# A transformer block on eight cores: quantisation moved between the matmul groups, and second buffers in the scan

## What was changed

Three things are changed. In p3 the gate buffers get two slots, chosen by the chunk, and the one strided copy into ecols becomes sixteen copies of one column. In p5 the transposing DMAs are issued in four groups of 16, each after the four tiles that it reads, rather than all after the last tile. In p78 the tiles of the next segment are listed after the groups m = 2, 5, 8 and 11 of the present one, and their scale row after m = 13; the tiles of segment 0 come first, as they did.

```diff
-            epos_all = E3(nc.sbuf_tensor("epos_all", [128, D], BF16))
-            eneg_all = E3(nc.sbuf_tensor("eneg_all", [128, D], BF16))
-            ecols = E3(nc.sbuf_tensor("ecols", [128, HN], F32))
-            qg_all = E3(nc.sbuf_tensor("qg_all", [128, D], BF16))
+            epos_b = E3(nc.sbuf_tensor("epos_b", [128, 2 * D], BF16))
+            eneg_b = E3(nc.sbuf_tensor("eneg_b", [128, 2 * D], BF16))
+            ecols_b = E3(nc.sbuf_tensor("ecols_b", [128, 2 * HN], F32))
+            qg_b = E3(nc.sbuf_tensor("qg_b", [128, 2 * D], BF16))
             s_tmp = E3(nc.sbuf_tensor("s_tmp", [128, 128], F32))
-            kh_all = E3(nc.sbuf_tensor("kh_all", [128, D], BF16))
-            kt_all = E3(nc.sbuf_tensor("kt_all", [128, D], BF16))
+            kh_b = E3(nc.sbuf_tensor("kh_b", [128, 2 * D], BF16))
+            kt_b = E3(nc.sbuf_tensor("kt_b", [128, 2 * D], BF16))
             a_bf = E3(nc.sbuf_tensor("a_bf", [128, 2 * 512], BF16))
...
-                kb.guard_wait("vector", ("ktall",))
+                kb.guard_wait("vector", ("ktall", sl))
                 v_ktall = d("vector", lambda e, sl=sl: e.tensor_tensor(
-                    kt_all[:, :], ktc[:, sl * D:(sl + 1) * D],
+                    kt_b[:, sl * D:(sl + 1) * D], ktc[:, sl * D:(sl + 1) * D],
                     en_tm[:, sl * D:(sl + 1) * D], OP.mult), "V")
 
...
                 kb.wait("vector", "A", kb.cnt["A"])
-                kb.guard_wait("vector", ("ecols",))
-                vext = d("vector", lambda e: e.tensor_copy(
-                    ecols[:, :],
-                    hap(epos_all, 127, [[D, 128], [128, HN], [1, 1]])), "V")
+                kb.guard_wait("vector", ("ecols", sl))
+                for hh in range(HN):
+                    vext = d("vector", lambda e, sl=sl, hh=hh: e.tensor_copy(
+                        ecols_b[:, sl * HN + hh:sl * HN + hh + 1],
+                        epos_b[:, sl * D + 128 * hh + 127:sl * D + 128 * hh + 128]),
+                        "V" if hh == HN - 1 else None)
 
                 kb.dwait("vector", v_q)
                 kb.dwait("vector", v_k)
-                kb.guard_wait("vector", ("qgall",))
+                kb.guard_wait("vector", ("qgall", sl))
                 d("vector", lambda e, sl=sl: e.tensor_tensor(
-                    qg_all[:, :], qc[:, sl * D:(sl + 1) * D], epos_all[:, :], OP.mult), "V")
-                kb.guard_wait("vector", ("khall",))
+                    qg_b[:, sl * D:(sl + 1) * D], qc[:, sl * D:(sl + 1) * D],
+                    epos_b[:, sl * D:(sl + 1) * D], OP.mult), "V")
+                kb.guard_wait("vector", ("khall", sl))
                 d("vector", lambda e, sl=sl: e.tensor_tensor(
-                    kh_all[:, :], kcb[:, sl * D:(sl + 1) * D], eneg_all[:, :], OP.mult), "V")
+                    kh_b[:, sl * D:(sl + 1) * D], kcb[:, sl * D:(sl + 1) * D],
+                    eneg_b[:, sl * D:(sl + 1) * D], OP.mult), "V")
                 v_gates = kb.cnt["V"]
-                kb.guard_set(("ecols",), "V", v_gates)
-                kb.guard_set(("eall", 0), "V", v_gates)
-                kb.guard_set(("eall", 1), "V", v_gates)
-
...
-                kb.guard_set(("ktall",), "T", vT_end)
-                kb.guard_set(("qgall",), "T", vT_end)
-                kb.guard_set(("khall",), "T", vT_end)
+                kb.guard_set(("ktall", sl), "T", vT_end)
+                kb.guard_set(("qgall", sl), "T", vT_end)
+                kb.guard_set(("khall", sl), "T", vT_end)
+                kb.guard_set(("ecols", sl), "T", vT_end)
+                kb.guard_set(("eall", 0, sl), "V", v_gates)
+                kb.guard_add(("eall", 0, sl), "T", vT_end)
+                kb.guard_set(("eall", 1, sl), "V", v_gates)
+                kb.guard_add(("eall", 1, sl), "T", vT_end)
...
                 kb.guard_set(("h2qs", sl), *vsq)
-
-            kb.wait("sync", "D_h2q0", kb.cnt.get("D_h2q0", 0))
-            kb.wait("sync", "D_h2q1", kb.cnt.get("D_h2q1", 0))
-            fb_last = {}
-            for m in range(ND):
-                for j in range(4):
-                    vfb = kb.dma("sync",
-                                 h2qfm[:, m * T + 512 * j:m * T + 512 * (j + 1)],
-                                 hap(sp_h2q, (512 * j) * D + 128 * m, [[D, 512], [1, 128]]),
-                                 f"fb{(m * 4 + j) % 4}", transpose=True)
-                    fb_last[(m * 4 + j) % 4] = vfb
+                if tt % 4 == 3:
+                    j = tt // 4
+                    kb.wait("sync", "D_h2q0", kb.cnt.get("D_h2q0", 0))
+                    kb.wait("sync", "D_h2q1", kb.cnt.get("D_h2q1", 0))
+                    for m in range(ND):
+                        vfb = kb.dma("sync",
+                                     h2qfm[:, m * T + 512 * j:m * T + 512 * (j + 1)],
+                                     hap(sp_h2q, (512 * j) * D + 128 * m, [[D, 512], [1, 128]]),
+                                     f"fb{m % 4}", transpose=True)
+                        fb_last[m % 4] = vfb
             kb.guards[("h2qfm",)] = list(fb_last.values())
...
                 kb.guard_add(("gut",), *vsp)
-                return vsp
-
-            for seg in range(NQ):
-                sp_last = {}
-                for tt in range(4 * seg, 4 * seg + 4):
-                    v_ = p7_tile(tt)
-                    sp_last[v_[0]] = v_
+                sp7[tt // 4][vsp[0]] = vsp
+
+            def xs2_prep(seg):
                 kb.wait("tensor", "V", kb.cnt["V"])
                 kb.guard_wait("tensor", ("bank", 5))
                 vtr = d("tensor", lambda e, seg=seg: e.transpose(
@@ -1368,6 +1372,8 @@
                     stg_f[0:4, 0:128], ps[5][0:4, 0:128]), "V")
                 kb.guard_set(("bank", 5), "V", vev)
                 kb.wait("sync", "V", vev)
+                for v_ in gq_last.values():
+                    kb.dwait("sync", v_)
                 vdm = kb.dma("sync",
                              xs2row[:, 512 * seg:512 * (seg + 1)]
                              .rearrange("o (r c) -> o r c", c=128),
@@ -1378,23 +1384,33 @@
                     xs2row[:, 512 * seg:512 * (seg + 1)],
                     xs2row[:, 512 * seg:512 * (seg + 1)],
                     ws_row[:, 2:3], None, OP.mult), "V")
-
-                kb.dwait("sync", vdm)
-                for v_ in sp_last.values():
+                xs2v[seg] = vxr
+                xs2dma[seg] = vdm
+
+            sp7 = [dict() for _ in range(NQ)]
+            xs2v = {}
+            xs2dma = {}
+            gq_last = {}
+            for tt in range(4):
+                p7_tile(tt)
+            xs2_prep(0)
+
+            for seg in range(NQ):
+                kb.dwait("sync", xs2dma[seg])
+                for v_ in sp7[seg].values():
                     kb.dwait("sync", v_)
                 kb.guard_wait("sync", ("guqf",))
-                vlast = {}
                 for ic in range(NIC):
-                    vlast[ic % 4] = kb.dma("sync",
-                                           guqf[:, ic * 512:(ic + 1) * 512],
-                                           hap(sp_guq, (512 * seg) * II + 128 * ic,
-                                               [[II, 512], [1, 128]]),
-                                           f"gq{ic % 4}", transpose=True)
+                    gq_last[ic % 4] = kb.dma("sync",
+                                             guqf[:, ic * 512:(ic + 1) * 512],
+                                             hap(sp_guq, (512 * seg) * II + 128 * ic,
+                                                 [[II, 512], [1, 128]]),
+                                             f"gq{ic % 4}", transpose=True)
                 kb.guard_wait("sync", ("x1qb",))
                 vx1 = kb.dma("sync", x1qb[:, :].rearrange("p (m t) -> p m t", t=512),
                              hap(sp_x1, 512 * seg, [[T, 128], [128 * T, ND], [1, 512]]),
                              "x1q")
-                kb.wait("tensor", "V", vxr)
+                kb.wait("tensor", "V", xs2v[seg])
                 kb.guard_wait("tensor", ("bank", 5))
                 vb3 = d("tensor", lambda e, seg=seg: e.matmul(
                     ps[5][:, 0:512], onesrow[:, 0:128],
@@ -1413,7 +1429,7 @@
                                      [[128, 128], [128 * 128, NIC], [1, 128]]),
                                  f"wdb{msl}")
                     bank = m % 2
-                    for v_ in vlast.values():
+                    for v_ in gq_last.values():
                         kb.dwait("tensor", v_)
                     kb.dwait("tensor", vwd)
                     kb.guard_wait("tensor", ("bank", bank))
@@ -1442,6 +1458,11 @@
                                 hap(y_fm, (128 * m) * T + 512 * seg, [[T, 128], [1, 512]]),
                                 out8[:, 512 * msl:512 * (msl + 1)], f"y{m % 4}")
                     kb.guard_set(("out8", msl), *vy)
+                    if seg + 1 < NQ:
+                        if m in (2, 5, 8, 11):
```

(36 more changed lines are left out.)

## The computation

```python
# attention, for each head, over chunks in order; G = cumsum(log_sigmoid(gk) / 16)
o = (Q * scale * exp(G)) @ S + tril(Qh @ Kh.T) @ V
S = S * exp(G_last) + Kw.T @ V
# feed-forward
def _quant_act(x):
    s = max(abs(x), axis=-1) / 127 + EPS
    return clip(round(x / s), -128, 127), s
def _qlinear(x, w):
    wq, ws = _quant_weight(w)      # round(w / mean|w|) in {-1, 0, 1}
    xq, xs = _quant_act(x)
    return (xq @ wq.T) * xs * ws
y = _qlinear(silu(_qlinear(x, w_gate)) * _qlinear(x, w_up), w_down)
```

## Baseline

| | |
|---|---|
| time, median of 2 runs | 8072.94 us (8072.23 to 8073.65) |
| profiled execution, its own time | 8062.28 us |
| its span, slowest core | 8060.7 us (cores 7985.5 to 8060.7) |
| TensorE matmul busy | 4750.2 us (59%) |
| VectorE busy | 2769.1 us (34%) |
| ScalarE busy | 940.1 us (12%) |
| chain that ended last | PE 33%, DMA 26%, DVE 21%, issue 7%, SPq 6% |

### One profiled run, no edit

One profiled execution on the slowest core, in us unless ns is written; L12 is line 12 of the kernel. 1 busy time (PEld: TensorE's weight loads), 2 busy tenths in 40 slices (PEclk: granted clock), 3 DMA queues, 4 the chain that ended last, 5 costly groups with the idle time before them and its releaser, 6 DMA issues.

```text
span 8060.7 us, 64025 instructions; the slowest of 8 cores (7985.5 to 8060.7 us)
## 1 busy us (share of the span) xinstructions
PE 4750.2 (59%) x20619; PEld 2113.5 (26%) x21006; DVE 2769.1 (34%) x4544; ACT 940.1 (12%) x1051; POOL 506.7 (6%) x592
## 2 busy tenths in 40 slices
PE   4441688568873333446005999999999082643719
PEld 1130233223321111112002444444444031221304
DVE  0036111001113444243524666666664303031121
ACT  0022122222233222101000000000000000000000
POOL 1100000000000000000000000000000010110101
PEclk6555889889985555678557999999999596876859
DMA  8933666555533222432234555555553454544545
GB/s 118 132 105 136 152 174 186 146 149 174 177 128 83 74 73 74 105 108 80 65 81 114 138 140 141 139 140 139 138 139 101 134 165 145 151 146 142 171 125 157
DMA packets 884574, 1044.62 MB, mean 130 GB/s; under 512 B 564722, under 2 KB 744963, under 8 KB 859667
## 3 DMA queue, kind: packets, MB, share of 16 engines
q0 software_dynamic: 179408, 436.36, 24.4%
q1 hardware_dynamic: 691012, 402.80, 17.3%
q10 hardware_dynamic: 13824, 201.33, 6.6%
HBM read 881.08 MB, written 209.72 MB: 135 GB/s over the span
## 4 chain that ended last, share of the span: by engine, by line
PE 33%; DMA 26%; DVE 21%; issue 7%; SPq 6%; ACT 3%; another core or an unknown queue 3%; DVEq 1%; ACTq 0%; POOLq 0%; POOL 0%
PE ps L492 13%; PE ps L1421 10%; DMA wf<-wuT 7%; SPq L98 6%; DMA wf<-wgT 4%; DMA wmbuf<-wmod 3%; PE ps L925 3%; DVE tf32c L1234 2%; DMA wsb<-wuT 2%; DVE i32c L1237 2%; PE ps L1259 2%; DMA gut<-sp_gu 2%; PE ps L1268 1%; DVE tf32g L1339 1%
## 5 line engine op out<-in xcount | busy, mean ns | idle before, releaser
L1259 PE MATMUL ps<-wqgbf,h2qfm 128*128 128x512 bf16 x4014 | 955.1, 390 | 608.8 <-DVE wqubf L1239 604.1
L1421 PE MATMUL ps<-guqf,wdb 128*128 128x512 bf16 x4014 | 891.0, 382 | 341.7 <-DMA guqf<-sp_guq 331.7
L1268 PE MATMUL ps<-wqubf,h2qfm 128*128 128x512 bf16 x4014 | 919.9, 379 | 4.3
L492 PE MATMUL ps<-h_all,wbuf 128*128 128x512 bf16 x3010 | 689.6, 390 | 289.1 <-ACT stg L501 117.8
L1259 PEld LDWEIGHTS ps<-wqgbf,h2qfm 128*128 128x128 bf16 x4096 | 408.4, 100 | 1119.0 <-issue 660.2
L1421 PEld LDWEIGHTS ps<-guqf,wdb 128*128 128x128 bf16 x4096 | 401.4, 98 | 835.7 <-issue 363.2
L1268 PEld LDWEIGHTS ps<-wqubf,h2qfm 128*128 128x128 bf16 x4096 | 400.8, 98 | 483.3
L492 PE MATMUL ps<-wbuf,h_all 128*128 128x512 bf16 x2007 | 458.8, 389 | 115.4 <-DVE stg L508 112.9
L1104 ACT ACTIVATE wsb<-wsb 128x4096 f32<-128x4096 f32 x96 | 347.2, 3617 | 1179.6 <-DVE wsum L1111 667.9
L492 PEld LDWEIGHTS ps<-h_all,wbuf 128*128 128x128 bf16 x3072 | 306.6, 100 | 672.7 <-issue 329.8
L1431 DVE TENSOR_TENSOR t<-ps,xsb 128x512 f32<-128x512 f32 x64 | 44.3, 692 | 1137.2 <-PE ps L1421 1124.9
(11 more groups left out here) (185 smaller groups left out, 3827.3 us busy)
## 6 DMA issues: line engine op xcount, KB each, us to landing
wdb<-sp_wqd POOLq DMA_DIRECT2D x64, 2048.0 KB, 12.6
wsb<-wgT ACTq DMA_DIRECT2D x32, 2048.0 KB, 8.5
wsb<-wuT ACTq DMA_DIRECT2D x32, 2048.0 KB, 9.6
wsb<-wdT ACTq DMA_DIRECT2D x32, 2048.0 KB, 9.0
wf<-wgT POOLq DMA_DIRECT2D x64, 1024.0 KB, 9.0
wf<-wuT POOLq DMA_DIRECT2D x64, 1024.0 KB, 9.4
wdf<-wdT POOLq DMA_DIRECT2D x64, 1024.0 KB, 10.6
wmbuf<-wmod POOLq DMA_DIRECT2D x48, 1024.0 KB, 11.4
```

The lines of the kernel that those rows point to most:

```text
L492: d("tensor", lambda e, lhsT=lhsT, rhs=rhs, k=k, bank=bank: e.matmul(ps[bank][:, 0:512], lhsT, rhs, start=(k == 0), stop=(k == ND - 1)), " ...
L1259: d("tensor", lambda e, k=k, tt=tt, gbank=gbank, icsl=icsl: e.matmul(ps[gbank][:, 0:512], h2qfm[:, k * T + 128 * tt:k * T + 128 * (tt + 1) ...
L1268: d("tensor", lambda e, k=k, tt=tt, ubank=ubank, icsl=icsl: e.matmul(ps[ubank][:, 0:512], h2qfm[:, k * T + 128 * tt:k * T + 128 * (tt + 1) ...
L1421: d("tensor", lambda e, ic=ic, msl=msl, bank=bank: e.matmul(ps[bank][:, 0:512], wdb[:, msl * NIC * 128 + 128 * ic:msl * NIC * 128 + 128 * ...
```

## Timing with the edit

Change in run time: -2.6%.

| | before | after |
|---|---|---|
| time, median | 8121.84 us (10 runs, 8070.68 to 8249.12) | 7879.34 us (11 runs, 7866.10 to 8060.19) |
| ratio, undisturbed runs alone | | 0.9736, 95% interval 0.9709 to 0.9762 |
| profiled execution, its own time | 8062.28 us | 7875.68 us |
| its span, slowest core | 8060.7 us | 7874.1 us |

The ratio, taken on the 8072.94 us of before, gives 7860 us (8072.94 x 0.9736).

What follows compares the result with a forecast made beforehand. The prediction saw the last stage as acting most, its quantisation, transposed load and matmuls not overlapping. Its sum was 8073 - 423 + 60 + 50 + 9 + 67 + 10 = 7846, say 7840 us, range 7760 to 7910.

Steps and rivals of the forecast that it cites:

- What leaves the path: Last stage: quantisation of segments 1 to 3 moves between earlier matmul groups, taking 3 x 141 = 423 us off.
- The transposed load: Last stage: the load of guqf, 84 us a segment, stays on the path because guqf has one buffer.
- What comes back in the groups: Last stage, matmul groups with tiles between them: stalls of 60, 50 and 9 us return part of the gain.
- VectorE's order: Last stage: evictions wait behind a tile's load and arithmetic; up to 5 us for each of 12 tiles, 60 us.
- the shared DMA engines: Last stage: tile loads and stores compete with wdb loads; an estimated 4 us more a tile, 50 us in all.
- 9 to the scale row: Last stage: the scale row placed between matmul groups costs 3 us each time, 9 us in all.
- the two banks: Last stage: two PSUM banks let TensorE run on for two groups of 14.2 us before waiting for an eviction.
- The scan: p3: ecols as sixteen copies, each waiting for the one before, adds 4.2 us 16 times, plus 67 us.
- the second slots: p3: second gate buffers free nothing, as engines keep their order and the shortened waits were met.
- The first quantisation: p5: same 64 transposes on the SyncE queue, earlier and ahead of the next tile's loads; plus 10 us.

## Looking back

### Why the prediction was right, and which of its terms were mis-sized

**The main cause.** The kernel became 2.6% faster (ratio 0.9736, interval 0.9709 to 0.9762) because the quantisation of segments 1 to 3 no longer stands between the matmul groups of one segment and the transposed load of the next. The last stage fell from 1797.8 to 1519.4 us, the medians of eight cores, and with the change of that stage alone it took 1522.2 us, while the scan and the first quantisation took what they took before. The forecast was 7840 us with a range of 7760 to 7910, and 8072.94 x 0.9736 is 7860 us.

**What leaves the path.** The forecast took 141 us a segment off it (134 for four tiles, 7 for the scale row). A period, from the first matmul of one segment to that of the next, took 453.2 us before (the mean of three), of which 226.2 were the groups and 83.2 the transposed load; the 143.8 that are left are what went. This step held.

**The transposed load.** The forecast let it stay at 84 us; the wait for it grew from 83.2 to 91.6 us (means of three), 8 us three times. About half of that is the start: the first transpose is now issued 1.3 to 1.7 us after TensorE has nothing left to do, and was issued 2.6 us before that. The other half is the issue of the 64, 86 to 88 us from the first to the last where 82 is the usual: a few of the first took 1.6 to 3.7 us each, where 1.26 is the usual. They now follow the last group at once, while weights for the next groups are still loading; before, these had landed during the quantisation. That the weights are the reason was not tried. Without the tile loads the wait was still 90 to 91 us, so those loads are not.

**What comes back in the groups.** The forecast gave 60 us to VectorE's order, 50 to the shared DMA engines and 9 to the scale row, 119 in all, 40 a segment. A stretch of sixteen groups grew by 43.8 us (226.2 to 270.0), so the sum was nearly right and its parts were not. On core 0, for each of the three segments, TensorE waited 23.0 us for the weights, 6.0 for VectorE's evictions and 3.6 at the scale row, and the matmuls took 13.3 us more than in the last segment, which has no tiles (237.5 against 224.2), some 46 in all. So VectorE's order was put at over three times its price (20 a segment), the DMA engines too low (17), and the clock was left out. Behind a wait of 4.8 us the granted clock over the next group was 0.87 (0.50, the lower of its two levels, up to 6627.3 us, and 1.00 from there on), and its 64 matmuls took 15.96 us in place of 13.97 at a clock of 1.00. That the sum came out near is luck: 42 us too much for VectorE stand against some 40 of the clock that were left out.

**Why the two banks mattered little.** The forecast had TensorE run on through two banks and then wait for the eviction. It does, but it has waited for its weights before that, and the time lost there shortens the later wait. Going round four banks took 5 us off the last stage, less than the cores differ by: the waits for evictions went, and those for the weights grew from 68.9 to 76.7 us on core 0. Leaving out the twelve tile loads took 102 us off the stage and brought the wait for the weights down to 7.5 us on core 0. That also shortens VectorE's absence, but four banks had covered the absence and gained nothing. What binds the interleaved groups is the weight load: on core 0 a median of 12.4 us alone, 18.4 beside a tile's load and 16.3 beside its store, against a group of 14.0 us. What the stores alone cost was not tried. The Trainium skill, in "DMA: Bandwidth & Descriptors", section "Queues, rings and completion order", says that each DMA engine takes turns between the queues that have work for it. This trace fits that, though it does not show the turns themselves: the loads of two queues made each other longer, the weights from 12.4 to 18.4 us and the tile from 7.8 to 11.5.

**The scan.** The forecast was plus 67 us for sixteen copies of one column, each waiting for the one before, and nothing for the second slots. The scan took 66 us more (862.4 to 928.5), and with the one strided copy put back and the second slots kept it took 864.0 us. Both halves held. The slots free nothing because the waits that they drop had been met: VectorE comes to the next chunk's factors only after its own last update of the chunk before, which itself waited for TensorE. In one chunk before the change, TensorE's last matmul of the previous chunk started at 2705.8 us, and VectorE came to the gated q at 2717.5.

**The first quantisation.** The forecast was plus 10 us; it took 11 us more (430.7 to 441.8). The transposes are on the same queue as the next tile's loads and ahead of them, so they moved and nothing overlapped.

**What was not in the sum.** The stage of the gate and up projections, whose code is the same, took 1951.0 us, and 1938.9 before. With the strided copy put back it took 1940.9. Why is open.

### What to carry to other kernels

Work that stands alone between two matmul stages is worth its whole length when another engine can do it under the matmuls, less what its transfers, loads and stores alike, take from the loads that feed them; so compare the landing time of the feeding load, alone and with the new transfer beside it, with the length of one group. A second buffer gives nothing where each engine takes its instructions in order and the wait that it drops had been met. One strided instruction split into sixteen that wait for each other costs its count times the step from start to start, here 0.25 us for copies of one column.

### What was not expected of the hardware

A VectorE operation of the quantisation that runs into GpSimd's issue of a weight load takes 2.8 us in place of 0.69: the one at 6623.69 us took 2.83, and the issue at 6623.28 took 2.75. The issues themselves are hardly longer than before (a mean of 2782 ns in the profile after, 2759 before), but five of those beside the groups took 2.85 to 3.30 us. The Trainium skill, in "SBUF — State Buffer", section "SBUF: two separate sides", says that VectorE in some modes and GpSimd lock each other out of a shared pair of ports for a whole instruction. The trace agrees in that VectorE's operation ended only 0.5 us after the issue; the other direction, which that section warns of, can be at most the 0.1 to 0.55 us by which those five issues were longer.

While a weight load was late, the next one was issued late as well: at 6623.28 us, 0.06 us after the one before had released TensorE, though its buffer had been free since about 6618.4, the end of the group before. From 6500 us on, on core 0, 18 of GpSimd's idle times, 274.9 us in all, end with nothing that the profile shows; before, on core 2, it was one of 12.6 us. What holds it was not tried.
